# In the last scan batch, gate and decay of the state move from GpSimd to VectorE, into a chunk's first slot

## What was changed

In the last batch alone, VectorE makes the gate of chunk c - 1 and then the decay of the state for chunk c, right behind `add_state` in the first slot of chunk c. GpSimd keeps both in the seven batches before. The operations have the same operands and sizes, and the same semaphores are counted up.

```diff
+            def last_decay(b, c):
+                dve.wait_ge(s_add, b * 14 + 2 * c)
+                dve.wait_ge(dec_in, (b + 1) * 16)
+                v.tensor_tensor(state_d[:, :].rearrange("p (q d) -> p q d", d=HD),
+                                state[:, :].rearrange("p (q d) -> p q d", d=HD),
+                                dec[:, :, c:c + 1].broadcast_to([P, NH, HD]), ALU.mult).then_inc(sd_done, 1)
+
+            def last_gate(st, c):
+                t = slice(c * CH, (c + 1) * CH)
+                dve.wait_ge(y_done, st.scan * NC + c + 1)
+                if c == 0:
+                    for bk, count in st.before().last_z():
+                        dve.wait_ge(in_free[bk], count)
+                v.tensor_tensor(zg[:, :, t], y[:, c % 2, :, :], zg[:, :, t], ALU.mult).then_inc(gate_done, 1)
...
                     if g == 0 and c > 0:
                         add_state(b, c - 1, 0)
                         add_state(b, c - 1, 1)
+                    if st.kind == "last" and g == 0 and c > 0:
+                        last_gate(st, c - 1)
+                        if c < NC - 1:
+                            last_decay(b, c)
...
                 y_all(b, NC - 1)
+                if st.kind == "last":
+                    last_gate(st, NC - 1)
...
# GpSimd
-                    if g == 1 and c > 0:
-                        gate(st, c - 1)
-                    if g == 1 and 1 <= c < NC - 1:
-                        decay_state(b, c)
+                    if st.kind == "body":
+                        if g == 1 and c > 0:
+                            gate(st, c - 1)
+                        if g == 1 and 1 <= c < NC - 1:
+                            decay_state(b, c)
...
-                gate(st, NC - 1)
+                if st.kind == "body":
+                    gate(st, NC - 1)
```

## The computation

```python
zxbcdt = u @ in_proj_w.T
z, xBC, dt_raw = jnp.split(zxbcdt, ...)
xBC = silu(conv(xBC) + conv_b);  x, B, C = split(xBC)
dt = softplus(dt_raw + dt_bias)
# in chunks of 64 tokens:
Y_diag = einsum('bzcn,bzsn,bzhcs,bzshp->bzchp', Cc, Bc, L, Xdt)
states = einsum('bzcn,bzch,bzchp->bzhpn', Bc, decay_states, Xdt)
hprev = hprev * dec[:, :, None, None] + st          # from chunk to chunk
Y_off = einsum('bzcn,bzhpn,bzch->bzchp', Cc, prev, exp(dA_cum))
y = Y_diag + Y_off + xh * D
yg = y * silu(z)
yn = yg * rsqrt(mean(yg * yg) + EPS) * norm_weight
x = layernorm(u + yn @ out_proj_w.T)
x = layernorm(x + ffn(x))
```

## Where the time went without the edit

| | before |
|---|---|
| time, median of 3 runs | 1717.51 us (1714.26 to 1717.83) |
| span of the profiled execution | 1719.0 us |
| PE busy | 1570.1 us, 91% |
| DVE busy | 1310.6 us, 76% |
| ACT busy | 906.4 us, 53% |
| POOL busy | 1115.4 us, 65% |
| POOL gate and decay in the last batch | 8 x 1.436 us and 6 x 2.229 us |

### Profiler output for the unedited kernel

The page is one execution under the profiler, slowest core; times in us unless marked ns, Lnnn a source line. Parts: engine busy times, 40 slices in busy tenths (PEclk is TensorE's granted clock), DMA queues, the critical chain, the costliest instruction groups (busy, mean ns, idle before and its releaser), DMA issues.

```text
span 1719.0 us, 39037 instructions
## 1 busy us (share of the span) xinstructions
PE 1570.1 (91%) x14272; PEld 769.6 (45%) x14272; DVE 1310.6 (76%) x2004; ACT 906.4 (53%) x1585; POOL 1115.4 (65%) x1099
## 2 busy tenths in 40 slices
PE   2789899999999999999999998878999999999997
PEld 1245445445445445444445444433444444444443
DVE  6769869968968969868977976747777777777774
ACT  2664454364354445445545444327666666666662
POOL 0348638828838838828846856958777767777773
PEclk9899999999999999999999998989999999999999
DMA  7031151152142042134124029220110111111101
GB/s 236 5 102 31 28 136 36 30 114 57 25 110 63 21 103 67 28 71 102 26 62 113 21 56 251 46 66 15 36 56 32 60 53 32 54 49 38 38 25 62
DMA packets 214765, 109.80 MB, mean 64 GB/s; under 512 B 133877, under 2 KB 185777, under 8 KB 214577
## 3 DMA queue, kind: packets, MB, share of 16 engines
q1 hardware_dynamic: 214576, 107.37, 23.5%
HBM read 80.57 MB, written 26.76 MB: 62 GB/s over the span
## 4 chain that ended last, share of the span: by engine, by line
PE 64%; DVE 11%; issue 9%; POOL 8%; ACT 5%; DMA 1%; SPq 0%; DVEq 0%; POOLq 0%; ACTq 0%
PE ps_in L781 16%; PE ps_in L941 8%; PE ps_yo L956 7%; PE ps_yd L956 7%; PE ps_in L803 6%; PE ps_s L941 4%; PE ps_t L941 4%; DVE pre L1293 3%; POOL xend L1688 3%; PE ps_yd L855 2%; PE ps_d L843 2%; PE ps_yo L867 2%; PE ps_t L828 2%; PE ps_s L880 2%; POOL y L1708 1%
## 5 line engine op out<-in xcount | busy, mean ns | idle before, releaser
L1089 ACT ACTIVATE decay<-ps_d 128x512 f32<-128x512 f32 x256 | 149.2, 592 | 242.5 <-PE ps_d L843 167.7
L781 PE MATMUL ps_in<-u_hi,w_hi 128*128 128x512 f16 x576 | 222.7, 387 | 33.4 <-DVE pre L1293 16.2
L1688 POOL TENSOR_TENSOR xend<-xpad,decay 128x256 f32<-128x256 f32 x256 | 207.8, 832 | 64.5 <-PE ps_yo L880 44.3
L803 PE MATMUL ps_in<-w_out,zg 128*128 128x512 f32 x512 | 233.0, 609 | 0.9
L781 PE MATMUL ps_in<-u_lo,w_hi 128*128 128x512 f16 x576 | 221.6, 385 | 0.0
L781 PE MATMUL ps_in<-u_hi,w_lo 128*128 128x512 f16 x576 | 221.6, 385 | 0.0
L1794 POOL TENSOR_TENSOR gate_sum<-gate_sum,gate_part 128x512 f32<-128x512 f32 x88 | 142.1, 1615 | 102.8 <-DVE gate_part L1609 102.4
L1381 DVE TENSOR_TENSOR mix<-decay,gb 128x1024 f32<-128x1024 f32 x128 | 194.0, 1516 | 16.9 <-ACT decay L1089 15.9
L1293 DVE SCALAR_TENSOR_TENSOR pre<-ps_in,cws,pre 128x511 f32<-128x511 f32 (+2 forms) x240 | 179.0, 746 | 28.5 <-ACT pre L1029 22.8
L803 PEld LDWEIGHTS ps_in<-w_out,zg 128*128 128x128 f32 x512 | 96.6, 194 | 133.9 <-issue 133.9
L1029 ACT ACTIVATE pre<-ps_in,cb,cws 128x512 f32<-128x512 f32 x80 | 62.3, 779 | 151.0 <-PE ps_in L781 151.0
(11 more groups left out here) (192 smaller groups left out, 3711.7 us busy)
## 6 DMA issues: line engine op xcount, KB each, us to landing
ebc<-e_dram SPq DMA_DIRECT2D x256, 64.0 KB, 2.8
u<-u_t SPq DMA_DIRECT2D x9, 1024.0 KB, 5.8
res<-u_tok SPq DMA_DIRECT2D x32, 256.0 KB, 3.3
x_dram<-res SPq DMA_DIRECT2D x32, 256.0 KB, 2.3
xa<-x_dram SPq DMA_DIRECT2D x8, 1024.0 KB, 5.9
xr<-x_dram SPq DMA_DIRECT2D x32, 256.0 KB, 2.6
out<-xr SPq DMA_DIRECT2D x32, 256.0 KB, 2.0
fw_words<-gu_words SPq DMA_DIRECT2D x32, 176.0 KB, 3.7
```

The costliest lines, as they stand in the source:

```text
L781: last = mm(ps_in[bk][:, :], w[:, k, col:col + P], u[:, k, :], start=(k == 0 and j == 0), stop=(k == KT - 1 and j == 2))
L803: last = mm(ps_in[bk][:, :], zg[:, k, tt * P:(tt + 1) * P], w_out[:, k, :], start=(k == 0), stop=(k == CT - 1))
L1089: ac(decay[:, n % NG, :, :].rearrange("p a b -> p (a b)"), ps_d[n % 2][:, :], ACT.Exp).then_inc(e_done, 1)
L1688: g_.tensor_tensor(xend[:, pairs, :], xpad[:, c % 2, pairs, :], decay[:, g, :, CH - 1:CH].broadcast_to([P, CT, 2 * HD]), ALU.mult).then_in ...
```

## On the chip

Run time stayed within half a per cent, down by 0.33%.

| | before | after |
|---|---|---|
| time, median of 20 runs each | 1719.12 us | 1713.80 us |
| ratio | | 0.9967 (95% interval 0.9958 to 0.9977) |
| span of the profiled execution | 1719.0 us | 1713.0 us |
| DVE busy | 1310.6 us | 1328.7 us |
| POOL busy | 1115.4 us | 1103.8 us |

The change makes the kernel faster, by 5.3 us between the medians. These are the stretches of the kernel after that answer to the earlier trace rows, again from one gate to the next in chunks 2, 3, 4 and 6 (us; then busy time of PE, PEld, DVE, ACT and POOL with counts, granted clock, DMA share, GB/s).

What follows compares the result with a forecast made beforehand. The prediction took GpSimd to bound the last batch's scan. Savings of 2.8 + 0.6 + 2 + 2 + 0.5 + 0.6 = 8.5 us gave 1709 us, 8 times in 10 between 1704 and 1714.5.

Steps and rivals of the forecast that it cites:

- GpSimd bounds the scan, and 8.5 us of work are left there: Last batch's scan: GpSimd busy for all but 0.2 to 0.3 us per chunk; without gate and decay about 8.5 us remain.
- VectorE gets 2.3 us and 1.4 us of stretching goes: Scan chunks: VectorE gains two multiplies, 2.3 us together, and loses 1.4 us by which fw_hi and GpSimd's decay delayed each other.
- The output projections: Chunks with an output projection, near TensorE's own length: two save 1 us each, the last nothing.
- The other chunks: Scan savings: about 2.8 us without decoding, 0.6 decoding-heavy, about 2 in the chunk at 1066, 0.5 in the first.
- The final gate: End of the last batch's scan: moving the last gate to VectorE saves 0.6 us.
- VectorE becomes the new bound where it decodes: Decoding chunks: VectorE needs 13.2 us against 12.3, three chunks lose 1 us each, 1719 us; chance of slower 0.04.
- The feed-forward stage is otherwise unchanged: Feed-forward stage behind the scan: starts earlier by the 8.5 us saved, otherwise unchanged.

## Looking back

### Why the prediction was right in direction and too large in size

The forecast was 1709 us, 8.5 us below a kernel then known by a median of 1717.5; over all runs the change takes 1719.12 to 1713.80 us, so 5.3 us. That lies inside the range of 1704 to 1714.5, 0.7 us from its upper end. The direction is right. The size is too large by about 60%: two steps of the account were wrong, and errors both ways in its terms partly cancelled.

**The main cause of the outcome.** In the last batch's scan GpSimd and VectorE take turns at the operations that hold most of each chunk: VectorE's multiplies of two SBUF tensors, such as its mixing (mix), its small weight operations, and GpSimd's multiplies and additions. So moving an operation from one to the other gives about what VectorE is quicker by: 1.26 against 0.69 us for the gate and 2.01 against 1.27 for the decay, 1.31 us a chunk, and not the 3.3 us that leave GpSimd's list. Over the four chunks without an output projection the change gave 1.17, 2.03, 1.74 and, in the first, -0.49 us, 4.45 us in all, where four times 1.31 is 5.2. The rule fits this sum better than any one chunk: in chunk 4 (which also takes in what chunk 3 had saved, 2.0 us) the gate alone gave 3.13 us and the decay alone 3.34, far more than the differences, so there a list of its own on GpSimd, and its order, still counted. How much comes from that order is open: before the change TensorE waited 4.21 us in chunk 4 and 3.56 in chunk 6 for GpSimd's fourth xend (the scaled input of the new state), which stood behind gate and decay, and afterwards no longer. No run moved the two behind it on GpSimd itself.

That the turns are the cause was shown by cutting VectorE's mixing multiplies to an eighth of their columns in the old kernel: GpSimd had the same list, but three of its xend fell from 2.88 to 1.95 us, its skip term from 2.02 to 1.04, and its whole list for chunk 6, which has no gap in either kernel, from 11.46 to 9.62 us. The kernel took 1710.22 us against 1718.88, ratio 0.9951 (0.9931 to 0.9970).

The lengths of whole chunks fit the turns less well. This is a sum worked out from rows of undisturbed operations: four xend 2.5, gate 1.26, decay 2.01, skip term 1.04, add_before 1.26, square sums 1.50 and two mixes 2.44 make 12.0 us, and 11.78 were measured before. With gate and decay at VectorE's durations it is 10.7, and 10.61 were measured after. But the same sums stand against 11.05 and 9.31 us in chunk 6, so part of the work overlaps there. And chunk 2 has a second account: in all six traces TensorE was idle in it for 2.53 to 6.16 us until a small DMA (lhs_d) had landed, and busy from there to the chunk's end but for 0.39 us, 6.5 to 7.4 us at a granted clock of 0.58 to 0.76. So the close fit in chunk 2 can be chance.

**"GpSimd bounds the scan, and 8.5 us of work are left there"** was half right. GpSimd was busy throughout, but part of that was waiting for VectorE's turn; its busy time in chunk 2 fell from 11.56 to 9.65 us.

**"VectorE gets 2.3 us and 1.4 us of stretching goes"** is the step that failed in its mechanism: it took the waiting of one small operation as lost, where it moves to others. It also took the 1.4 us off the stretch without decoding, which has no such operation. The weight operation fw_hi did fall from 1.74 to 0.33 us. But the waiting was not lost, it moved: in the same chunk the second mix rose from 1.65 to 2.29 us, fw_mag from 0.77 to 1.18, and gate and decay took 1.06 and 1.65 us. The row of 1.74 us had been read as a quirk of one pair of operations, when most operations of the two engines in these chunks show it.

**The output projections, "1 us each for two", gave nothing.** This is the term with the largest error, 2.35 us. One gave nothing (12.96 and 12.97 us) and the other lost 0.34 us (14.61 and 14.95). From the first new-state matmul of a chunk to that of the next, chunk 3 takes 12.96 or 12.97 us in all six traces, whatever GpSimd and VectorE do, and TensorE is busy for all of it (windows of the kernel before, chunks 3, 4 and 5, and after, chunks 3 and 5; chunk 4 has no projection):

```profile
1070.22:1083.18 12.96, 12.96 (x171) 6.85 (x170) 7.79 (x11) 4.15 (x11) 12.72 (x13) 1.00 0.66 133
1083.18:1095.51 12.33, 6.17 (x154) 3.70 (x153) 11.14 (x12) 4.78 (x11) 12.09 (x12) 1.00 0.37 78
1095.51:1110.12 14.61, 14.61 (x170) 7.35 (x170) 8.11 (x12) 3.94 (x10) 13.06 (x14) 0.88 0.13 17
```

```profile
1068.96:1081.93 12.97, 12.97 (x171) 6.86 (x171) 12.14 (x15) 3.84 (x11) 10.90 (x11) 1.00 0.75 145
...
1092.23:1107.18 14.95, 14.95 (x171) 7.54 (x170) 12.40 (x15) 3.46 (x9) 9.72 (x11) 0.86 0.13 16
```

The prediction had cut its windows from gate to gate, in which TensorE had 10.44 of 12.40 us, because each held a part of the next chunk. Cut at TensorE's own events the chunk shows no gap.

**The other chunks.** The one without decoding gave 1.74 us (2.8 forecast), the one with the most decoding 2.03 (0.6 forecast), chunk 2 gave 1.17 (2 forecast), the first one lost 0.49 (0.5 gain forecast). The forecast for the decoding chunk was too low, as it took VectorE's list alone and not what TensorE-bound chunk 3 had hidden. Why the first chunk lost is open.

**The final gate, "0.6 us".** It gave nothing that the rows show: behind it on VectorE stand the first xt_lo operations of the feed-forward stage, which TensorE waits for before its last output projection. From the last y_all to that projection it is 3.10 us before and 3.58 after. Still the part behind chunk 6 is 1.20 us shorter. TensorE's clock covers all of that and more: the 16 matmuls of the third projection take 8.89 and 8.14 us, those of the fourth 9.14 and 8.52, the granted clock in the latter 0.76 and 0.82. In the run with the gate alone they take 9.12 and 8.79, so why the clock came out as it did is left open.

**"VectorE becomes the new bound where it decodes"**, the forecast's way to a loss, happened in part. After the change its gaps from gate to gate are down to 0.07 us in chunk 2 and 0.14 in chunk 4. In chunk 4 one move alone is better than both: 9.20 us with the gate and 8.99 with the decay, against 10.30. With both moved TensorE waited 2.54 us for the mixing behind them, and 0.97 and 1.50 with one. As whole kernels (1714.58 and 1712.45 us, against 1713.80) their intervals overlap. The chunk as a whole still lost no time, 12.33 us before against 10.30.

**"The feed-forward stage is otherwise unchanged"** was right: 570.43 us before and 570.31 after.

A further floor lies in chunk 2: the landing of the small lhs_d transfer. With GpSimd's skip term and square sums cut to an eighth of their columns in the changed kernel, the first mix of a chunk fell to 1.23 and fw_mag to 0.34 us, yet TensorE sat idle for 6.16 us until that DMA landed, chunk 2 grew from 10.61 to 13.87 us, and the kernel took 1712.01 us, ratio to the kernel before 0.9962 (0.9944 to 0.9980), which can't be told from the change's own 0.9967. That an earlier issue of this transfer would free the time was not tried.

### What to carry to other kernels

Before you move work between VectorE and GpSimd, look at whether their operations stretch each other: if a short operation of one ends just after a long one of the other, count both lists as one, and take the difference of the two undisturbed durations as a first estimate of the gain, here 1.31 of 3.3 us a chunk (1.17 to 2.03 us were measured in three chunks, and a loss of 0.49 in one). Cut the windows at the events of the engine that you suspect, such as its first matmul of each chunk: a stage that has the same length to 0.01 us in every variant is not bound by what you are changing, and what is saved in it may show in the next one. And where one engine is nearly full, try each half of a move alone, chunk by chunk.

### What the runs showed of the hardware

- VectorE and GpSimd take turns also for short integer operations with one tensor from SBUF: fw_mag (128x352 int32, immediate operand) is 0.34 us alone and took 1.18 us behind GpSimd's skip term, and 2.15 us beside its decay in the run with the gate alone. The 128x512 TENSOR_TENSOR operations of VectorE with a PSUM input kept their 0.67 to 0.69 us. BATCH_NORM_STATS2 with one input of 128x512 f32 from SBUF did not wait: 0.68 us, over a square sum of GpSimd of 0.46 us.
- The same multiply takes GpSimd 1.26 us and VectorE 0.69 at 512 columns, and 2.01 and 1.27 at 1024 (1.22 at the shortest). The Trainium skill ("GPSIMD Engine Reference", section "Engine selection") gives GpSimd about 2 times VectorE's time for two-input operations; the ratios here are 1.8 and 1.6.
- With the DMA share at 1.0, the small lhs_d transfer took 4.8 to 6.8 us from issue to the matmul that waited for it in all six traces, in chunk 2, and TensorE was idle for 2.53 to 6.16 us before it.
